# First stage of a two-layer image network: the shared convolution moved to other PSUM banks, VectorE's loop written out, and a new order of the steps

**Profiler page.** How to read it: one execution, slowest core, us unless ns; L and a number is a source line. 1 busy time by engine, 2 the same in 40 slices (tenths; PEclk the granted TensorE clock), 3 DMA queues, 4 the chain that set the end, 5 groups by cost and what they waited for, 6 DMA issues and landing times.

```text
span 2018.7 us, 40348 instructions
## 1 busy us (share of the span) xinstructions
PE 1681.6 (83%) x9187; PEld 938.8 (47%) x9188; DVE 1492.9 (74%) x5236; ACT 1015.3 (50%) x1725; POOL 1051.0 (52%) x1198
## 2 busy tenths in 40 slices
PE   2678888888888829999999995589898959999958
PEld 2334444444444415555555552355555534444448
DVE  5767777776777757777777774877777657888857
ACT  1433443434444336777777773245656535555524
POOL 1002535544543556777777776335666445666620
PEclk7789999999999969999999997789999979999979
DMA  9500111111110124222222221312221023222146
GB/s 275 170 11 26 40 43 45 42 43 39 42 42 30 37 75 122 78 82 78 81 77 82 77 69 47 105 38 79 73 75 38 22 64 100 82 77 80 35 114 220
DMA packets 180064, 149.06 MB, mean 74 GB/s; under 512 B 19303, under 2 KB 161823, under 8 KB 179961
## 3 DMA queue, kind: packets, MB, share of 16 engines
q1 hardware_dynamic: 153336, 98.05, 17.6%
q0 software_dynamic: 26624, 49.93, 7.3%
HBM read 76.00 MB, written 77.34 MB: 76 GB/s over the span
## 4 chain that ended last, share of the span: by engine, by line
PE 53%; DVE 21%; ACT 9%; issue 9%; DMA 3%; POOL 2%; ACTq 1%; SPq 1%; DVEq 0%; POOLq 0%
PE banks L769 12%; PE banks L771 12%; PE banks L770 11%; PE banks L764 9%; PE banks L982 5%; ACT work L1099 5%; ACT work L1196 2%; PE banks L992 2%; DVE small L1483 1%; DVE small L1487 1%; PE banks L781 1%; DVE small L1512 1%; DVE small L1500 1%; POOL slot_rows L634 1%; ACT work L1129 1%
## 5 line engine op out<-in xcount | busy, mean ns | idle before, releaser
L655 POOL DMA_INDIRECT ffn_rows<-work x448 | 485.9, 1085 | 236.7 <-issue 167.6
L634 POOL DMA_INDIRECT slot_rows<-work,small x384 | 385.0, 1003 | 317.6 <-DVE small L1675 142.4
L764 PE MATMUL banks<-small,work 128*128 128x128 f32 x1216 | 176.7, 282 | 139.4 <-ACT work L1099 110.9
L1894 DVE TENSOR_TENSOR work<-work 128x512 f16<-128x512 f32 x376 | 261.3, 695 | 12.5
L769 PE MATMUL banks<-work,wa_h 128*128 128x512 f16 x576 | 227.4, 395 | 41.6 <-ACT work L1129 41.5
L769 PE MATMUL banks<-work,wb_h 128*128 128x512 f16 x648 | 247.2, 381 | 9.4 <-DVE work L1931 4.7
L770 PE MATMUL banks<-work,wb_h 128*128 128x512 f16 x648 | 246.9, 381 | 0.0
L771 PE MATMUL banks<-work,wb_l 128*128 128x512 f16 x648 | 246.9, 381 | 0.0
L764 PEld LDWEIGHTS banks<-small,work 128*128 128x128 f32 x1216 | 142.8, 144 | 205.0 <-issue 103.2
L1910 DVE SCALAR_TENSOR_TENSOR work<-banks,small,work 128x512 f32<-128x512 f32 x216 | 161.7, 749 | 102.1 <-ACT work L1210 102.1
L770 PE MATMUL banks<-work,wa_h 128*128 128x512 f16 x576 | 226.6, 393 | 0.0
(11 more groups left out here) (336 smaller groups left out, 3171.2 us busy)
## 6 DMA issues: line engine op xcount, KB each, us to landing
wa_l<-slot_rows SPq DMA_DIRECT2D x112, 264.0 KB, 2.9
work<-ffn_rows SPq DMA_DIRECT2D x32, 512.0 KB, 5.3
work<-in_x SPq DMA_DIRECT2D x16, 512.0 KB, 3.3
ffn_rows<-small SPq DMA_DIRECT2D x32, 256.0 KB, 3.8
out_image<-work SPq DMA_DIRECT2D x16, 512.0 KB, 3.1
ffn_rows<-work POOLq DMA_INDIRECT x448, 2.2
slot_rows<-work,small POOLq DMA_INDIRECT x384, 2.3
slot_rows<-small SPq DMA_DIRECT2D x17, 264.0 KB, 4.3
```

Source lines behind the costliest of these rows:

```text
L634: pool_e.indirect_dma_start(slots, bass.IndirectOffsetOnAxis(ap=slot_i[:, row_buffer(p, i, k), tt:tt + 1], axis=0), rows[row_buffer(p, i, ...
L655: pool_e.indirect_dma_start(dst, bass.IndirectOffsetOnAxis(ap=idg[old.v][:, qq, 0:1].bitcast(I32), axis=0), yt[old.u][:, qq, :], None, bou ...
L764: last = pe.transpose(dst[:, tt * P:(tt + 1) * P], x, ident)
L1894: dve.tensor_tensor(gl[i.u][:, j, :], g32[j], gh[i.u][:, j, :], ALU.subtract).then_inc(sem(p + "gl_done"), 1)
```

**Starting point.**

| | before |
|---|---|
| median of 3 runs | 2024.89 us |
| profiled execution | 2020.43 us (span 2018.7 us) |
| TensorE busy | 1681.6 us (83%) |
| VectorE busy | 1492.9 us (74%) |
| ScalarE busy | 1015.3 us (50%) |
| granted TensorE clock, mean | 0.939 |
| chain that ended last | PE 53%, DVE 21%, ACT 9%, issue 9% |

**Reference program.**

```python
# x: 16 images, 128 channels, 32 x 32, float32
x = x + L0_conv(ln_c(x))        # the first stage of the kernel; this is where the change acts
t = to_tokens(x); t = t + L0_ffn(ln_t(t)); x = from_tokens(t)   # 8 experts, top 2, hidden 341, gated
x = x + L1_conv(ln_c(x))        # per-channel 3x3 with weights computed per image
t = to_tokens(x); t = t + L1_ffn(ln_t(t)); x = from_tokens(t)   # 8 experts, top 1, hidden 512

def L0_conv(x, ...):
    pooled = mean(x, axis=(2, 3))                       # per image
    logits = silu(pooled @ router_w1.T + b1) @ router_w2.T + b2
    gate = top-2 of softmax(logits) over 4 experts, renormalised, under 0.01 set to 0
    shared = silu(group_norm(shared_w @ x))             # 1x1 convolution, 8 groups
    expert_e = silu(group_norm(conv3x3(x, expert_w[e])))
    return shared + sum over e of gate[e] * expert_e
```

**Patch.**

- The shared convolution writes to tp, the banks in which images are turned, instead of the pair that it shared with expert j = 1 (new function home). Its matmuls are issued earlier, after 7 of the 9 taps of the first half of j = 2, and no longer wait for the Silu of j = 1. TensorE's turn of the next image into tp now waits for the Silu of j = 0, and comes after two taps of j = 1 instead of ahead of them.
- VectorE's first stage is written out for all 16 images (straight) instead of a loop over pairs of images. ScalarE's loop has two images more written out ahead of it (peeled=2); TensorE keeps its loop.
- VectorE takes the first steps of routing (route_choose) beside group_affine of j = 1 instead of last in the step, and group_stats of j = 0 ahead of a_gates. ScalarE normalises the routed rows after the Silu of j = 0 instead of before it.
- The second network's weights: five of the eight maxima are taken one step earlier, the high halves come one and two steps later, and the low halves in steps 1, 2 and 3.

```diff
@@ -97,23 +97,30 @@
     return min(value, last) if isinstance(value, int) else value
 
 
-def sweep(eng, n, step, line=None, count=0, per=2, first=-1, behind=2):
-
-
-    for t in range(first, per):
+def sweep(eng, n, step, line=None, count=0, per=2, first=-1, behind=2, peeled=1):
+
+
+    for t in range(first, per * peeled):
         step(Img(t // per, t % per, per))
     if line:
         line.enter(count)
-    with eng.Fori(1, n // per - 1) as q:
+    with eng.Fori(peeled, n // per - 1) as q:
         if line:
-            line.next_pass(q - 1)
+            line.next_pass(q - peeled)
         for k in range(per):
             step(Img(q, k, per))
         if line:
             line.end_pass()
     if line:
-        line.leave(n // per - 2)
+        line.leave(n // per - 1 - peeled)
     for t in range(n - per, n + behind):
+        step(Img(t // per, t % per, per))
+
+
+def straight(eng, n, step, per=2, first=-1, behind=2):
+
+
+    for t in range(first, n + behind):
         step(Img(t // per, t % per, per))
 
 
@@ -396,6 +403,10 @@
 
             return 0 if j == 2 else 1
 
+        def home(j):
+
+            return tp if j == 0 else pair[of(j)]
+
         sm_a = psum[:, 6, :]
         sm_b = psum[:, 7, :]
 
@@ -813,7 +824,7 @@
                 pe.matmul(sm_a[:, 0:2], group, me2[:, of(j), :], start=True, stop=True).then_inc(sem(f"A_gn_done{j}"), 1)
 
             def conv_half(i, j, half, regs, taps=range(TAPS)):
-                dst = pair[of(j)][:, half * 512:(half + 1) * 512]
+                dst = home(j)[:, half * 512:(half + 1) * 512]
                 h0 = half * (H // 2)
                 if j == 0:
                     rhs = [x[i.u][:, h0 + 1:h0 + 1 + H // 2, 1:1 + W] for x in (pad_h, pad_l)]
@@ -829,21 +840,24 @@
             def a_step(i):
                 older, old, nxt = i + (-2), i + (-1), i + 1
                 regs = []
-                if live(nxt, IMAGES):
-                    pe.wait_ge(sem(f"x_loaded{nxt.u}"), nxt.h * 16 + 16)
-                    if some(nxt.b):
-                        pe.wait_ge(sem("A_padl_done"), nxt.b)
-                    turn(tp, [xcm[nxt.u][:, tt * P:(tt + 1) * P] for tt in range(TPI)]).then_inc(sem("A_xt_done"), 1)
                 if live(i, IMAGES):
                     pe.wait_ge(sem("A_gate_ready"), i.b + 1)
                     apart(pe)
                     regs += [pe.value_load(eidx[0:1, i.u, k:k + 1], min_val=0, max_val=EC - 1) for k in range(2)]
-                    pe.wait_ge(sem("A_silu0"), i.b + 1)
-                    conv_half(i, 1, 0, regs, range(3))
+                    if some(i.b):
+                        pe.wait_ge(sem("A_silu1"), i.b)
+                    conv_half(i, 1, 0, regs, range(2))
+                if live(nxt, IMAGES):
+                    pe.wait_ge(sem(f"x_loaded{nxt.u}"), nxt.h * 16 + 16)
+                    if some(nxt.b):
+                        pe.wait_ge(sem("A_silu0"), nxt.b)
+                    turn(tp, [xcm[nxt.u][:, tt * P:(tt + 1) * P] for tt in range(TPI)]).then_inc(sem("A_xt_done"), 1)
+                if live(i, IMAGES):
+                    conv_half(i, 1, 0, regs, range(2, 4))
                 if live(old, IMAGES):
                     group_mean(old, 2)
                 if live(i, IMAGES):
-                    conv_half(i, 1, 0, regs, range(3, TAPS))
+                    conv_half(i, 1, 0, regs, range(4, TAPS))
                 if live(older, IMAGES):
                     positions("A_", older)
                 if live(i, IMAGES):
@@ -851,6 +865,8 @@
                 if live(old, IMAGES):
                     pe.wait_ge(sem("A_acc2"), old.b + 1)
                     pe.wait_ge(sem("A_ntm"), upto(old.b + 3, IMAGES))
+                    if not live(nxt, IMAGES):
+                        pe.wait_ge(sem("A_silu0"), IMAGES)
                     turn(tp, [acc[old.u][:, tt * P:(tt + 1) * P] for tt in range(TPI)]).then_inc(sem("A_tok_done"), 1)
                     a_logits(old)
                 if live(i, IMAGES):
@@ -866,8 +882,6 @@
                     if some(i.b):
                         pe.wait_ge(sem("A_silu2"), i.b)
                     conv_half(i, 2, 0, regs, range(3))
-                if isinstance(i.b, int) and i.b == 0:
-                    spread_scales(2)
                 if live(nxt, IMAGES):
                     pe.wait_ge(sem("A_padh_done"), nxt.b + 1)
                     if some(nxt.b - 1):
@@ -876,23 +890,21 @@
                 if live(i, IMAGES):
                     conv_half(i, 2, 0, regs, range(3, 5))
                     group_mean(i, 1)
-                    conv_half(i, 2, 0, regs, range(5, 8))
+                if isinstance(i.b, int) and i.b == 0:
+                    spread_scales(2)
+                if live(i, IMAGES):
+                    conv_half(i, 2, 0, regs, range(5, 7))
                 if live(nxt, IMAGES):
                     pe.wait_ge(sem("A_hb"), nxt.b + 1)
                     if some(nxt.b):
                         pe.wait_ge(sem("A_gn_read1"), nxt.b)
                     pe.matmul(sm_a[:, 16:16 + EC], hb[0:8, nxt.u, :], w2r[0:8, :], start=True, stop=True).then_inc(sem("A_r2_done"), 1)
-                if live(i, IMAGES):
-                    conv_half(i, 2, 0, regs, range(8, TAPS))
-                    conv_half(i, 2, 1, regs, range(1))
-                if live(nxt, IMAGES):
                     pe.wait_ge(sem("A_padl_done"), nxt.b + 1)
-                    if some(nxt.b):
-                        pe.wait_ge(sem("A_silu1"), nxt.b)
                     conv_half(nxt, 0, 0, regs)
                     conv_half(nxt, 0, 1, regs).then_inc(sem("A_conv_done0"), 1)
                 if live(i, IMAGES):
-                    conv_half(i, 2, 1, regs, range(1, 4))
+                    conv_half(i, 2, 0, regs, range(7, TAPS))
+                    conv_half(i, 2, 1, regs, range(4))
                 if live(nxt, IMAGES):
                     group_mean(nxt, 0)
                 if live(i, IMAGES):
@@ -1126,7 +1138,7 @@
                 elif some(i.b):
                     act.wait_ge(sem(f"A_acc{(1, 0, 2)[j]}"), i.b)
                 par = of(j)
-                act.activation(act_o[par], pair[par], ACT.Silu, scale=gsb[:, par, 0:1], bias=gsb[:, par, 1:2]).then_inc(sem(f"A_silu{j}"), 1)
+                act.activation(act_o[par], home(j), ACT.Silu, scale=gsb[:, par, 0:1], bias=gsb[:, par, 1:2]).then_inc(sem(f"A_silu{j}"), 1)
 
             def a_step(i):
                 old, nxt = i + (-1), i + 1
@@ -1153,31 +1165,30 @@
                 if live(nxt, IMAGES):
                     act.wait_ge(sem("A_r1_done"), nxt.b + 1)
                     act.activation(h8[0:8, nxt.u, :], sm_a[0:8, 8:9], ACT.Silu, scale=1.0 / PIX, bias=b1r[0:8, :]).then_inc(sem("A_h8"), 1)
-                if isinstance(i.b, int) and i.b == 0:
-                    direct_high(range(4))
                 if live(i, IMAGES):
                     a_silu(i, 1)
                 if live(nxt, IMAGES):
                     act.wait_ge(sem("A_gshift"), nxt.b + 1)
                     act.activation(gam[:, 4:5, 0:EC], g_shift, ACT.Exp).then_inc(sem("A_gexp"), 1)
                 if live(old, IMAGES):
-                    route_rows("A_", old)
-                if live(old, IMAGES):
                     route_exp("A_", old)
                 if live(nxt, IMAGES):
                     a_silu(nxt, 0)
                 if live(old, IMAGES):
-
+                    route_rows("A_", old)
                     if some(old.b):
                         act.wait_ge(sem("A_scattered_rows1"), old.b * (16 * TPI))
                     act.wait_ge(sem("A_rows_ready"), old.b + 1)
                     act.activation(rows[1][:, :, 0:C], rows[0][:, :, 0:C], ACT.Copy).then_inc(sem("A_rows2_ready"), 1)
 
                 if isinstance(i.b, int) and i.b == 0:
+                    act.wait_ge(sem("parked"), 16)
+                if isinstance(i.b, int) and i.b == 1:
+                    direct_high(range(4))
+                if isinstance(i.b, int) and i.b == 2:
                     direct_high(range(4, 8))
-                    act.wait_ge(sem("parked"), 16)
-
-            sweep(act, IMAGES, a_step)
+
+            sweep(act, IMAGES, a_step, peeled=2)
 
             def ffn(p, n, nj, gated, out_scale):
                 nb = 2 if gated else 4
...
@@ -1405,24 +1422,27 @@
             dve.wait_ge(sem("plain_copied"), NPL)
             dve.sem_inc(sem("setup_done"), 1)
 
-            def late_maxima():
+            def late_maxima(ks):
 
                 dve.wait_ge(sem("loaded_d"), LOADED["d"])
-                for k in range(8):
+                for k in ks:
                     dve.tensor_reduce(slot_f[:, k // 4, k % 4:k % 4 + 1], direct_chunk(k)[0], AX_X, ALU.max,
                                       apply_absolute_value=True).then_inc(sem("dve_steps"), 1)
                     seen = L.step()
                     yield
                 dve.wait_ge(sem("dve_steps"), seen)
 
-            def late_scales():
+            def late_largest():
 
```

(60 more changed lines are left out.)

**Forecast.** No engine is full in the first stage, where TensorE stands 102 us in waits; later stages unchanged. 45 + 10 - 5 + 7 = 57 us; 2024.9 - 57 = 1968 us, range 1940 to 1995.

**Outcome.** The edit saved 2.4% of the run time.

The median went from 2024.14 us (4 runs, 2018.56 to 2025.06) to 1975.34 us (4 runs, 1975.06 to 1977.34), 48.8 us less. The ratio of the two is 0.9761, with a 95% interval of 0.9745 to 0.9776. The profiled execution took 1975.22 us, its span 1973.5 us.

A forecast was written before the change was run, and what follows sets the result against it.

The forecast's parts named there:

- The Silu waits: First stage: TensorE's 61.8 us of waits for a Silu fall by about 45 us, through the shared convolution's own banks and earlier place.
- The feared case: First stage: VectorE becomes the clock, gates come late, TensorE waits 3 us or more per image; about 2035 us; slower 0.05.
- The stalls in one image's pattern: First stage, kernel before: some 7.5 us of TensorE stalls in a pattern of 38.8 us per image.
- The loop of VectorE: First stage: 2.8 us per pass, 14.0 us in five, feeds TensorE's 16.2 us for group statistics; written out, about 10 us go.
- The wait for the normalised image: First stage: TensorE's wait of 24.4 us stays and grows by 5 us, because the turn that feeds it comes later.
- The start-up: Start of first stage: five maxima fit VectorE's 6.1 us gap, the rest of the weight split is spread over later images; 7 us less.

**Why the prediction was nearly right, and which terms were not.**

The forecast was 1968 us (1940 to 1995), faster; the measurement is 1975.34 us.

**Main cause: TensorE no longer waits for the Silu of j = 0 and j = 1.** In ten steady images it stood 44.4 us for them before the change and 0 us after, and its idle time fell from 62.4 to 20.6 us. Two parts of the change do this together. With the banks and TensorE's order put back, the kernel took 2000.55 us, 25.2 us more than the changed kernel, and had 18.9 us of these waits; with VectorE's and ScalarE's old order put back and the new banks kept, it took 2033.06 us, more than the 2024.14 us before the change. The parts do not add up one by one: put back singly, the four of them cost 25.2, 57.7, 12.9 and 6.1 us, 102 us together, where the whole change gave 48.8 us.

**The Silu waits, forecast to fall by 45 of 61.8 us: mis-sized, and credited to one part of two.** All of them went. The prediction gave the gain to the banks and the earlier shared convolution, and saw the new order of VectorE only as a risk. But the banks gain only with that order, which is worth 57.7 us beside them. Beside the old banks it is worth far less: the kernel with the old banks and TensorE's old order is 23.6 us faster than the one before, and if the missing loop and the spread of the weights are worth 12.9 and 6.1 us there too, some 5 us are left for the order (an estimate). With VectorE's and ScalarE's old order and the new banks, VectorE starts the shared convolution's statistics 3.2 us after its end, and ScalarE, whose program has the routing's exponential ahead of the Silu of j = 0, waits for the routing and then loads a table; that Silu starts 10.8 us after the end of the shared convolution. With the new order the statistics start after 0.7 us and the Silu after 7.5 us. With the old one TensorE also waits 19.7 us in ten images for the Silu of j = 0 at the turn, and 11.7 us for the statistics of j = 0. Which step of the new order does most of this was not tested. The feared case, in which the gates come late and TensorE waits for them, did not occur: of the 20.6 us that TensorE still idles in ten images, 20.2 us are for the normalised image. The stalls in one image's pattern, which the prediction put at some 7.5 us, come to 7.0 us (38.83 us with 31.87 us busy); its sum does not use them.

**The loop of VectorE, forecast as 10 us less waiting for group statistics: near in size, only partly by that way.** With the loop put back the kernel took 1988.21 us, 12.9 us more. VectorE reaches the statistics of j = 2 with a wait of 0.3 us at most in the changed kernel, so little of a stop there is hidden; its waits of 1.5 to 3.2 us on the same line stand ahead of the statistics of j = 1. But the 11.1 us of stops in ten images came through as 7.4 us of idle time of TensorE, 4.0 us of it for group statistics and 3.4 us for the normalised image, and as 7.4 us of busy time at a lower clock (0.91 instead of 0.93). In the kernel before, too, TensorE waited only 0.9 to 1.0 us for the statistics of j = 2 behind each of the five stops, 4.7 us in all, so 10 of the 16.2 us could not go by that way. The Trainium skill, "Runtime: NRT & Kernel Launch", section "Instruction fetch mechanics", says that a taken branch whose target is outside the fetched window stalls the engine until its instructions arrive. The trace agrees as far as it goes: 2.8 us per pass with no wait that the profile shows ("issue"), ahead of the statistics of j = 2, and none once the loop is written out. It does not show the fetch itself.

**The wait for the normalised image, forecast as 5 us more: right in direction for the steady images, not for the stage.** It is 20.2 us in ten steady images where it was 13.2 us, and 24.6 us over the stage where it was 24.4 us. The reason given, the later turn, fits: with the banks and TensorE's order put back, the turn comes first again and the wait is 13.6 us in ten images.

**The group statistics: the 4.7 us in ten steady images went, but the sum over the stage rose, from 16.2 to 19.4 us.** Two waits of the start-up make up most of it, 8.3 and 7.3 us, each right behind one of the two stands of VectorE for the high halves (6.5 and 5.3 us).

**The start-up, forecast as 7 us: right in size.** With the split of the weights put back the kernel took 1981.39 us, 6.1 us more. VectorE stands 11.8 us for high halves, which the prediction did not see; the gain is what is left after that.

**The step that failed: TensorE's clock was left out of the sum.** The prediction took the matmuls to run as before. In ten steady images the same 1731 matmuls kept TensorE busy 337.7 us instead of 327.5 us, at a granted clock of 0.93 instead of 0.97. Those 10.2 us took back a quarter of the 41.8 us of idle time that went. This is more than the 7.3 us between the forecast and the measurement; that the larger relief from the Silu made up for part of it is luck.

**What to carry to other kernels.**

When waits are removed from TensorE, read its busy time on the same instructions before and after, and not only its idle time: a quarter of the gain was paid back in the clock. A pause can cost more than its length: here, useless matmuls that filled 18 us of pauses in ten images made them 22.6 us shorter, in spite of 21 us more work. How much a given pause costs has to be measured, since some passed without a trace. Freeing a buffer helps only if the chains of the other engines reach its release in time, so the buffer and the order have to be changed and tested together.

**What the runs showed of the hardware that was not expected.**

TensorE's clock falls to its lower level for a stretch behind the turn for the routing. This is the changed kernel's timeline there: a pause of 1.98 us, eight turns, 16 matmuls of 8 columns, and then matmuls of 512 columns that take 0.63 us and start every 0.43 us, where they start every 0.22 us at the higher of the two levels (1.2 and 2.4 GHz).

```profile
429.48 1.09 PE L775 MATMUL banks<-small,work 128*128 128x128 f32 x8 [1.98 <-ACT work L1111]
430.41 2.80 PE L792 MATMUL banks<-small,work 128*128 128x8 f32 x16
433.07 0.59 PE L780 MATMUL banks<-work,wa_h 128*128 128x512 f16 x1
433.45 0.63 PE L781 MATMUL banks<-work,wa_h 128*128 128x512 f16 x1
433.87 0.63 PE L782 MATMUL banks<-work,wa_l 128*128 128x512 f16 x1
...
437.71 0.48 PE L782 MATMUL banks<-work,wa_l 128*128 128x512 f16 x1
```

In the changed kernel the pause is about 2 us in all ten steady images, and a slow stretch of 7 to 12 matmuls followed in each. Before the change the pause was 1.4 to 1.5 us in eight of the ten, and none of them was followed by one; it was 0.76 us in the other two, which already had slow matmuls earlier in the same image (in one from 445.39 us on, behind the wait for the Silu), and both were. But a pause of 1.50 us in the image just ahead of these ten (261.60 us) was followed by eight slow matmuls.

Two runs with the same nine useless matmuls per image show what this is worth. With them in the pause the kernel took 1952.4 us, with a clock of 1.00 in the steady images; behind the turn, 2005.0 us, with a clock of 0.93. On the same 1821 matmuls TensorE was busy 333.2 and 358.3 us in ten images, and idle 2.5 and 20.4 us: the clock cost more than the pauses. The pause alone does not decide it: behind two of ten such pauses in the second run no matmul of 512 columns was slow, and with the banks and TensorE's order put back, pauses of 1.3 to 1.4 us were followed by slow ones in six of ten images. The Trainium skill, "TensorE: Matmul & The Clock Gate", section on PSUM-queue depth-cycling, describes a kernel in which short idle times between groups of matmuls make the clock go back and forth. The runs here agree: 0.93 in the steady images with pauses of about 2 us, 1.00 with the pause filled.

An estimate from these rows puts a price on the clock in each kernel. The nine extra matmuls take 2.06 us at the higher level (448.41 to 450.47 us in the run with the pause filled), so the kernel's own work needs 333.2 - 20.6 = 312.6 us in ten images at that level. The lower clock then costs 14.9 us before the change, 25.1 us in the changed kernel, 32.5 us with VectorE's loop put back, and 46.2 us with the old order of VectorE and ScalarE. By this estimate the clock is why that last kernel is slower than the kernel before though TensorE idles 10 us less in it. What sets when the clock falls is left open. Useful work in the pause, such as three taps of j = 1 moved ahead of the turn, was not tried.
